# Two chunks ahead of the loop in another order, and the value bias carried by raised rows

**Trace summary.** How to read it: one execution, slowest core, us unless ns; L and a number is a source line. 1 busy time by engine, 2 the same in 40 slices (tenths; PEclk the granted TensorE clock), 3 DMA queues, 4 the chain that set the end, 5 groups by cost and what they waited for, 6 DMA issues and landing times.

```text
span 302.5 us, 5001 instructions
## 1 busy us (share of the span) xinstructions
PE 288.4 (95%) x1567; PEld 241.0 (80%) x1567; DVE 233.3 (77%) x677; ACT 176.5 (58%) x290; POOL 119.4 (39%) x160
## 2 busy tenths in 40 slices
PE   6999798999999999999999999999999999999990
PEld 2688676889887898879888888889887888777990
DVE  4476768976888698976888698976888678758854
ACT  1276824766455835766455834776455834686980
POOL 1444336134733256134743255134733244113702
PEclk9999999999999999999999999999999999999997
DMA  5919100010200001010200001010200011000011
GB/s 149 381 56 362 56 0 2 1 37 2 69 0 7 28 15 55 0 35 0 69 0 16 19 28 42 0 35 0 69 0 0 0 41 28 2 0 0 2 35 40
DMA packets 14848, 12.71 MB, mean 42 GB/s; under 512 B 978, under 2 KB 13140, under 8 KB 14836
## 3 DMA queue, kind: packets, MB, share of 16 engines
q1 hardware_dynamic: 13600, 9.45, 10.1%
q0 software_dynamic: 992, 2.90, 2.9%
q10 hardware_dynamic: 244, 0.20, 0.2%
HBM read 10.44 MB, written 2.10 MB: 41 GB/s over the span
## 4 chain that ended last, share of the span: by engine, by line
PE 87%; DVE 6%; POOL 2%; issue 2%; ACT 2%; DVEq 0%; POOLq 0%
PE bank L410 25%; PE bank L411 25%; PE bank L383 9%; PE bank L393 4%; PE bank L356 2%; PE bank L365 2%; PE bank L369 2%; PE bank L479 2%; PE bank L473 1%; PE bank L401 1%; PE bank L486 1%; PE bank L348 1%; PE bank L315 1%; PE bank L349 1%; PE bank L350 1%
## 5 line engine op out<-in xcount | busy, mean ns | idle before, releaser
L659 ACT ACTIVATE gelu_t<-bank,vec 128x512 f32<-128x512 f32 (+1 forms) x72 | 47.2, 656 | 52.7 <-PE bank L411 52.4
L410 PE MATMUL bank<-h_hi,ffn_hi 128*128 128x512 f32 (+1 forms) x180 | 66.2, 377 | 0.5 <-DVE h_lo L876 0.5
L411 PE MATMUL bank<-h_lo,ffn_hi 128*128 128x512 f32 (+1 forms) x180 | 64.9, 369 | 0.0
L410 PE MATMUL bank<-g_hi,ffn_hi 128*128 128x512 f32 (+1 forms) x144 | 52.0, 371 | 0.0
L411 PE MATMUL bank<-g_lo,ffn_hi 128*128 128x512 f32 (+1 forms) x144 | 51.7, 368 | 0.0
L651 ACT ACTIVATE silu_h<-bank,vec 128x512 f32<-128x512 f32 (+1 forms) x36 | 23.0, 641 | 29.0 <-PE bank L411 29.0
L410 PEld LDWEIGHTS bank<-h_hi,ffn_hi 128*128 128x128 f32 x180 | 33.8, 188 | 7.2 <-issue 1.0
L411 PEld LDWEIGHTS bank<-h_lo,ffn_hi 128*128 128x128 f32 x180 | 33.8, 188 | 5.1
L890 DVE TENSOR_TENSOR h_lo<-gelu_t,h_hi 128x512 fp32r<-128x512 f32 (+1 forms) x36 | 26.7, 759 | 12.8 <-ACT h_hi L661 12.7
L1088 POOL TENSOR_SCALAR h_hi<-silu_h 128x512 fp32r<-128x512 f32 (+1 forms) x36 | 26.1, 725 | 22.0 <-DVE silu_h L870 22.0
L410 PEld LDWEIGHTS bank<-g_hi,ffn_hi 128*128 128x128 f32 x144 | 27.0, 188 | 5.3 <-issue 0.2
(11 more groups left out here) (125 smaller groups left out, 568.3 us busy)
## 6 DMA issues: line engine op xcount, KB each, us to landing
ffn<-in_ffn_w SPq DMA_DIRECT2D x5, 512.0 KB, 9.0
ffn_hi<-in_ffn_w POOLq DMA_DIRECT2D x5, 512.0 KB, 5.6
x_res<-in_x SPq DMA_DIRECT2D x8, 256.0 KB, 2.9
x_in<-in_x SPq DMA_DIRECT2D x7, 256.0 KB, 2.9
out_x<-y_out SPq DMA_DIRECT2D x7, 256.0 KB, 2.4
att<-in_att_w SPq DMA_DIRECT2D x1, 320.0 KB, 4.3
ffn<-in_ffn_w SPq DMA_DIRECT2D x1, 256.0 KB, 9.2
ffn_hi<-in_ffn_w POOLq DMA_DIRECT2D x1, 256.0 KB, 8.6
```

The source lines that it names most:

```text
L410: pe.matmul(ps, ffn_hi[:, w], hi, start=start, stop=False)
L411: return pe.matmul(ps, ffn_hi[:, w], lo, start=False, stop=stop)
L659: act.activation(gelu_t[:, m, s], bank[b0 + m][:, s], ACT.Gelu, scale=col(scale + m))
```

**Old kernel.**

| what | value |
|---|---|
| median of 3 executions | 303.33 us (302.69 to 304.88) |
| the profiled execution | 304.39 us, span 302.5 us |
| TensorE busy | 288.4 us (95%) |
| VectorE busy | 233.3 us (77%) |
| ScalarE busy | 176.5 us (58%) |
| GpSimd busy | 119.4 us (39%) |
| granted clock of TensorE, mean | 0.995 |

**Task.**

```python
def attn(x, ln_g, ln_b, W_h, b_h, W_qk, b_qk, os_gamma, os_beta, rel_emb, W_out, b_out):
    normed = layernorm(x) * ln_g + ln_b              # x: rows of 256 tokens, 128 wide
    v, gate = split(silu(normed @ W_h + b_h))        # 256 each
    qk = silu(normed @ W_qk + b_qk)                  # 128
    quad_q, lin_q, quad_k, lin_k = qk * os_gamma + os_beta
    sim = quad_q @ quad_k.T / 32 + rel_pos_bias(rel_emb) * 128 ** 0.5   # in groups of 32
    quad_out = relu(sim) ** 2 @ v
    lin_out = lin_q @ (lin_k.T @ v / n)
    return (gate * (quad_out + lin_out)) @ W_out + b_out + x
def ffn(x, w1, w2, h1, h2, w3, scales):              # ternary weights, 512 wide
    h = silu(x @ w1) * (x @ w2)
    return gelu(gelu(h @ h1) @ h2) @ w3
x = x + layernorm(attn(layernorm(x)))
x = x + layernorm(ffn(layernorm(x)))
```

**Change tried.** Ahead of the loop:

- The one-hot table and the embedding of the relative bias get 96 rows of zeros, set by GpSimd; each half of the product signals for itself.
- The second chunk's input is loaded second, and its statistics are taken before the weights are scaled.
- Of the idle products, three behind the relative product go, one ahead of the first projection becomes two, and three and five around the transposes of x1_hat become four ahead of the second mix.
- The six column products stand ahead of the first transposes. The second chunk's transposes stand between the halves of the first mix, its qk projection ahead of the first output projection; the transposes of x1_hat stand between the halves of the second mix.
- The weights are rounded and split in two parts, the values' part last.

In all chunks: the transposed normalized rows get 1 added when they are rounded. The values' bias, divided by 128, is added to all rows of their weights; the biases are computed from ln_b - ln_g, and the value projection's fourth product (ones by bias rows) goes.

```diff
-KEEP_BUSY = 1
-WARM_UP = 5, 3
-WAIT_NORM, WAIT_SPLIT = 3, 5
+WARM_UP, WAIT_SPLIT, WAIT_WEIGHTS = 5, 2, 4
...
-        hot = sb("hot", [BUCKETS, GROUP * GROUP])
-        rel = sb("rel", [BUCKETS, 1])
+        hot = sb("hot", [P, GROUP * GROUP])
+        rel = sb("rel", [P, 1])
...
-        lnb_pair = sb("lnb_pair", [P, BR])
-        bias_raw = sb("bias_raw", [BR, HID])
-        bias_sum = sb("bias_sum", [BR, HID])
-        bias_rnd = sb("bias_rnd", [BR, HID], F32R)
-        bias_rows = sb("bias_rows", [P, HID], F32R)
-        ones_r = sb("ones_r", [P, P], F32R)
+        b_less_g = sb("b_less_g", [P, P])
+        bias_raw = sb("bias_raw", [P, HID])
+        bias_sum = sb("bias_sum", [P, HID])
...
             load_residual(0)
+            sp.dma_start(x_in1[:, :, :], x_chunks[1]).then_inc(x1_loaded, 16)
             sp.dma_start(vec[:, :], vectors).then_inc(vec_in, 16)
             sp.dma_start(att[:, 0:WOUT], att_w[:, 0:WOUT]).then_inc(att_in, 16)
             sp.dma_start(ident[:, :], identity).then_inc(ident_in, 16)
-            sp.dma_start(x_in1[:, :, :], x_chunks[1]).then_inc(x1_loaded, 16)
...
                     pe.matmul(ps, xt_lo[:, cols(t)], att_hi[:, w], start=False, stop=False)
-                    pe.matmul(ps, xt_hi[:, cols(t)], att_lo[:, w], start=False, stop=False)
-                    last = pe.matmul(ps, ones_r[:, :], bias_rows[:, :], start=False, stop=True)
+                    last = pe.matmul(ps, xt_hi[:, cols(t)], att_lo[:, w], start=False, stop=True)
...
             pe.wait_ge(consts_set, 1)
-            keep_busy(WARM_UP[0])
+            keep_busy(WARM_UP)
+            pe.wait_ge(hot_padded, 4)
             pe.wait_ge(rel_in, 32)
             for n in range(2):
-                last = pe.matmul(bank[B_REL[n]][0:1, :], rel[:, :], hot[:, n * CHUNK:(n + 1) * CHUNK],
-                                 start=True, stop=True)
-            last.then_inc(rel_ps, 1)
-            keep_busy(WARM_UP[1])
+                pe.matmul(bank[B_REL[n]][0:1, :], rel[:, :], hot[:, n * CHUNK:(n + 1) * CHUNK],
+                          start=True, stop=True).then_inc(rel_ps, 1)
+            pe.wait_ge(att_in, 16)
+            pe.wait_ge(b_less_g_set, 1)
+            for k in range(KH + 1):
+                last = pe.matmul(bank[B_BIAS][:, HID + k:HID + k + 1], att[:, WG + k * P:WG + (k + 1) * P],
+                                 b_less_g[:, 0:1], start=True, stop=True)
+            last.then_inc(bias_ps, 1)
             pe.wait_ge(ident_in, 16)
             turn_x_hat(0)
-            pe.wait_ge(att_in, 16)
-            pe.wait_ge(lnb_set, 1)
-            pe.matmul(bank[B_BIAS][0:BR, 0:HID], lnb_pair[:, :], att[:, WV:WV + HID],
+            pe.matmul(bank[B_BIAS][:, 0:HID], b_less_g[:, :], att[:, WV:WV + HID],
                       start=True, stop=True).then_inc(bias_ps, 1)
-            for k in range(KH + 1):
-                last = pe.matmul(bank[B_BIAS][:, HID + k:HID + k + 1], att[:, WG + k * P:WG + (k + 1) * P],
-                                 col(C_LNB), start=True, stop=True)
-            last.then_inc(bias_ps, 1)
-            keep_busy(KEEP_BUSY)
+            keep_busy(WAIT_SPLIT)
             project_qk(0)
             project_gate(0)
             similarities(0)
-            pe.wait_ge(rel_row_set, 1)
+            pe.wait_ge(rel_row_set, 2)
             linear_scores(0)
-            pe.wait_ge(bias_split, 1)
+            pe.wait_ge(att_split, 2)
             project_v(0)
-            mix(0)
+            mix(0, [0])
             turn_x_hat(1)
+            mix(0, [1])
+            project_qk(1, bank_is_free=True)
             pe.wait_ge(out_w_in, 16)
             project_out(0)
-            project_qk(1, bank_is_free=True)
             project_gate(1, [0])
+            similarities(1)
             project_v(1)
-            similarities(1)
             linear_scores(1)
             project_gate(1, [1])
-            pe.wait_ge(v_set, 3)
+            pe.wait_ge(v_set, 4)
             pe.wait_ge(lo_summed, len(FFN_PIECES))
             pe.matmul(bank[B_SPARE][0:1, 0:len(FFN_PIECES)], ones[:, :], lo_sums[:, :],
                       start=True, stop=True).then_inc(lo_ps, 1)
-            mix(1)
-            keep_busy(WAIT_NORM, B_V[1])
+            keep_busy(WAIT_WEIGHTS, B_V[1])
+            mix(1, [0])
             turn_x1_hat(0)
-            keep_busy(WAIT_SPLIT, B_V[1])
+            mix(1, [1])
...
             def round_x_hat(i):
                 act.wait_ge(xt_ps, i + 1)
-                act.copy(xt_hi[:, :], bank[B_TURN][:, :]).then_inc(xt_hi_set, 1)
+                act.activation(xt_hi[:, :], bank[B_TURN][:, :], ACT.Identity,
+                               bias=ones[:, :]).then_inc(xt_hi_set, 1)
...
-            act.dma_start(rel[:, :], rel_emb).then_inc(rel_in, 16)
-            act.dma_start(hot[:, :], one_hot).then_inc(rel_in, 16)
+            act.dma_start(hot[0:BUCKETS, :], one_hot).then_inc(rel_in, 16)
+            act.dma_start(rel[0:BUCKETS, :], rel_emb).then_inc(rel_in, 16)
             act.wait_ge(consts_set, 1)
 
             act.activation(unused[:, :], ones[:, :], ACT.Silu)
-            for row in (0, GROUP):
-                act.dma_start(bias_raw[row:row + 1, :], bias_v).then_inc(bias_in, 16)
+            act.dma_start(bias_raw[:, :], bias_v.partition_broadcast(P)).then_inc(bias_in, 16)
             act.dma_start(bout[:, :], b_out.partition_broadcast(P)).then_inc(bout_in, 16)
 
-            act.wait_ge(rel_ps, 1)
-            for n in range(2):
-                last = act.mul(rel_row[:, n * CHUNK:(n + 1) * CHUNK], bank[B_REL[n]][0:1, :], float(DIM) ** 0.5)
-            last.then_inc(rel_row_set, 1)
+            def scale_rel_row(n):
+                act.wait_ge(rel_ps, n + 1)
+                act.mul(rel_row[:, n * CHUNK:(n + 1) * CHUNK], bank[B_REL[n]][0:1, :],
+                        float(DIM) ** 0.5).then_inc(rel_row_set, 1)
+            scale_rel_row(0)
             act.wait_ge(att_scaled, 1)
-            act.copy(att_hi[:, :], att_g).then_inc(att_rounded, 1)
+            act.copy(att_hi[:, WG:WOUT], att_g[:, WG:WOUT]).then_inc(att_rounded, 1)
+            scale_rel_row(1)
             round_x_hat(0)
             act.wait_ge(gqk_set, 1)
             activations_qk(0)
+            act.wait_ge(att_scaled, 2)
+            act.copy(att_hi[:, WV:WG], att_g[:, WV:WG]).then_inc(att_rounded, 1)
             linear_heads(0)
             activations_gate(0)
             weigh_other_tile(0)
...
             sum_ffn_low(1)
             round_x_hat(1)
             sum_ffn_low(2)
+            sum_ffn_low(3)
             act.wait_ge(quad_heads, 1)
             activations_qk(1)
             linear_heads(1)
             activations_gate(1, [0])
-            sum_ffn_low(3)
+            sum_ffn_low(4)
             activations_v(1)
-            sum_ffn_low(4)
             weigh_other_tile(1)
+            activations_gate(1, [1])
             sum_ffn_low(5)
-            activations_gate(1, [1])
             round_x1_hat(0)
...
             def low_x_hat(i):
                 dve.wait_ge(xt_hi_set, i + 1)
-                dve.tensor_tensor(xt_lo[:, :], bank[B_TURN][:, :], xt_hi[:, :].bitcast(F32),
-                                  ALU.subtract).then_inc(xt_lo_set, 1)
+                dve.scalar_tensor_tensor(xt_lo[:, :], bank[B_TURN][:, :], 1.0, xt_hi[:, :].bitcast(F32),
+                                         ALU.add, ALU.subtract).then_inc(xt_lo_set, 1)
...
-            def gate_mix(i):
-                for k in range(KH):
+            def gate_mix(i, blocks=range(KH)):
+                for k in blocks:
...
-            dve.memset(ones_r[:, :].bitcast(F32), 1.0)
-            dve.memset(lnb_pair[:, :], 0.0)
-            dve.memset(rel_bias[:, :], MASKED)
-            dve.memset(bias_rows[:, :].bitcast(F32), 0.0)
-            dve.memset(bias_raw[:, :], 0.0).then_inc(consts_set, 1)
+            dve.memset(rel_bias[:, :], MASKED).then_inc(consts_set, 1)
             x_statistics(0)
 
-            dve.wait_ge(consts_set, 1)
             dve.wait_ge(vec_in, 16)
-            for c in (0, GROUP):
-                last = dve.tensor_copy(lnb_pair[:, c:c + 1], col(C_LNB))
-            last.then_inc(lnb_set, 1)
+            dve.tensor_tensor(b_less_g[:, :], col(C_LNB).broadcast_to([P, P]), col(C_LNG).broadcast_to([P, P]),
+                              ALU.subtract).then_inc(b_less_g_set, 1)
+            dve.wait_ge(x1_loaded, 16)
+            for t in range(TILES):
+                last = dve.bn_stats(bn["x"][:, t, :], x_in1[:, t, :])
+            last.then_inc(bn_done["x"], 1)
             dve.wait_ge(att_in, 16)
             dve.tensor_scalar(att_g, att[:, 0:WOUT], col(C_LNG), None, ALU.mult).then_inc(att_scaled, 1)
             x_normalize_twice(0)
+            dve.wait_ge(bn_done["x"], 1)
+            for t in range(TILES):
+                last = dve.bn_aggr(mv["x"][:, t, :], bn["x"][:, t, :])
+            last.then_inc(mv_done["x"], 1)
             dve.wait_ge(att_rounded, 1)
```

(49 more changed lines are left out.)

**Estimate beforehand.** TensorE, busy 288.4 of 302.5 us, was taken to bound the kernel. 4.9 us ahead of the loop plus 2.8 in it made 7.7, less a fifth for VectorE waits 6.3: 297.0 us predicted, range 294.0 to 300.5.

**After the run.** The kernel now needs 1.3% less time.

The changed kernel took 301.1 us (median of 18 executions, 299.93 to 301.8), the kernel before 304.9 us (18, 302.66 to 307.24). The ratio is 0.9868, 95% interval 0.9846 to 0.9891: about 4.0 us faster, outside the forecast range.

What follows compares the result with a forecast made beforehand.

Steps and rivals of the forecast that it cites:

- the 2.8 us for the products removed in the loop: In the loop: four value bias products fewer per chunk, 0.47 us each chunk, 2.8 us over six later chunks.
- the 1.5 us for an earlier first projection: Ahead of the loop: three warming products go and six column products precede the transposes, so the first projection starts 1.5 us earlier.
- a fifth of its whole sum of 7.7 us: Whole kernel: share of the 7.7 us summed gain expected lost to waits on VectorE, leaving 6.3 us.
- The clock's 1.0 us ahead of the loop: Relative bias's product: zero rows count as work, raising TensorE's clock microseconds earlier; 1.0 us counted on projections and relative product.
- The two chunks' bias products, 0.9 us: Ahead of the loop: dropping the value projection's bias products in the first two chunks gives 0.9 us.
- The transposes of x1_hat, 1.5 us: Second mix, ahead of the loop: half the mix moved behind the transposes covers rounding and splitting; 1.5 us.
- The sum ahead of the loop, 4.9 us: Ahead of the loop: first projection 1.5, clock 1.0, bias products 0.9, x1_hat transposes 1.5; later weight loads don't hold it up.
- The way to slower: VectorE's second-chunk statistics and wider bias work delay the mix, loop's freed time becomes weight waits: 305 us; slower, chance 0.02.

**Why the prediction was wrong.**

The direction was right and the size was not: 6.3 us were forecast and about 4.0 measured (ratio 0.9868, 0.9846 to 0.9891). The predicted 297.0 us also started from 303.3 us, the median of three executions of the kernel before; that of 18 is 304.9. Two steps failed above all: the 2.8 us for the products removed in the loop, and the 1.5 us for an earlier first projection.

The main cause of the measured gain, as the traces have it, is the new order of work behind the first chunk's output. From the start of that output (y_att, the attention's result for the first chunk) to the loop's first product the changed kernel takes 11.90 us and the kernel before 15.08: 3.2 of the 3.5 us between the two profiled spans. Four profiles with the new order have 11.90 or 11.91 us in this stretch, whatever was done ahead of it, and four with the old order 15.08, 16.74, 16.75 and 16.75. About 1.2 us of it lie on VectorE's chain, most of it (1.0) because the second chunk's biased similarities and squares stand ahead of the first chunk's norm, while that waits for its root, and no longer among its steps. About 2 us is TensorE's: the transposes of x1_hat (the rows behind the attention, normalized) used to start 2.2 us after their operand, behind the whole second mix and three idle products, and now start 0.2 us after it, between the halves of the mix. No run put this order back alone.

A third part shows in most executions and not in the profile of the kernel before. In three of the four profiles with the old order the granted clock falls to 0.50 during the second mix, which then takes 5.38 us in place of 3.69; in the four with the new order it does not fall there. The three have a mean clock of 0.987 or 0.988, the one without the fall 0.995. Of 19 executions of the kernel before on one chip 13 have 0.986 to 0.988, with a median of 305.9 us, and 6 have 0.994 or 0.995, with 303.7 us. So the usual execution of the kernel before most likely has the fall, and there the new order gains nearer 4.9 us than 3.2. That the order is what keeps the clock up was not tried by itself.

**The loop's 2.8 us: wrong, and the largest error (0.2 us measured).** The prediction took 24 products at 0.12 us off TensorE, since it is busy nearly everywhere, and expected a fifth of its whole sum of 7.7 us to be lost to waits on VectorE (which leaves 6.2 us, where it wrote 6.3). Of the 2.8 us nearly all was lost, and to waits for other engines. With those products alone taken from the kernel before it took 305.94 us, ratio 1.0024 (0.9986 to 1.0062), and an iteration 33.86 us, as before. The products stand beside a second chain of about the same length: the last GELU pair (1.27 us), the loading of ScalarE's table (1.28 us), qk (0.69 us), then z on ScalarE and the linear heads on GpSimd (2.08 us). TensorE's time went into waits for these two: of 0.47 us removed from an iteration 0.23 went ahead of the transposes of z and 0.24 around the linear scores. That they are the limit was tested: with one head operation of 1.04 us left out of GpSimd, the changed kernel's iteration fell from 33.81 to 33.57 us, while the kernel before stayed at 33.83. A busy share near 1 said that TensorE was rarely idle, not that its products bound the iteration: the four bias products filled the time of a wait.

**The clock's 1.0 us ahead of the loop: the mechanism was right, but the change undid it.** The zero rows do raise the clock early: alone, in the kernel before, they gave 0.9928 (0.9894 to 0.9962), 2.2 us, and y_att started 3.0 us earlier. The gain comes with its own variation: in five profiles with zero rows the relative product took 2.23, 2.82, 3.39, 3.57 and 3.57 us by the timelines, and in three without them 3.56 or 3.57 us. In the changed kernel y_att started 0.15 us earlier only. The attention weights landed at 9.76 us in place of 6.12, TensorE stood idle for 2.79 us, and the projections met a clock of 0.50 until about 15.8 us.

**The first projection's earlier start, 1.5 us: wrong by a load that was not looked at.** The prediction counted TensorE's queue and the old end of x_hat (the first chunk's normalized rows), 8.28 us. It passed over two other things in the diff: 256 KB of the second chunk's rows now ahead of the weights, and a bias broadcast to 128 rows beside them. x_hat stands behind the scaling of the weights on VectorE, so it started at 10.25 us in place of 7.17, and the first projection ran at 13.50 us in place of 13.77. Of that the last 0.6 us were the two idle products ahead of it, stepping at the lower clock: its rows were rounded at 12.86 us. With the old order of loads the changed kernel took 299.06 us (ratio 0.9818, 0.9747 to 0.9888) and its loop started 1.8 us earlier; with only the broadcasts later it took 300.53 us and its loop started 0.75 us earlier. Both brought the weights to about 7.5 us. The intervals of these two overlap that of the change; the 1.8 and 0.75 us are read from single traces.

**The two chunks' bias products, 0.9 us: half of it was there, and spent at once.** The first chunk's values took 1.43 us in place of 1.89. The second chunk's transposes (0.44 us), now inside the first mix, took that up, so that of 0.27 us from the earlier projection and 0.46 from the values y_att kept 0.15. Behind the second chunk's products TensorE waits in both kernels (1.13 us before, 1.48 after), so their removal bought nothing that the traces show.

**The transposes of x1_hat, 1.5 us: right, and too small.** Their part gave about 2 us, and the 1.2 us gained on the way to x1_hat were not counted.

The sum ahead of the loop, 4.9 us, was thus missed by 1.6 us (3.3 measured), and the loop's by 2.6. The way to slower, that VectorE's wider bias work delays the mix and the loop's freed time turns into waits, was right in its second half; that took the gain away and cost nothing. The mix was not delayed: the second one started 0.8 us earlier (36.25 us in place of 37.08).

What stays open: what the new order is worth by itself, and whether it is what keeps the clock up in the second mix. The fall there would also explain a part of why the executions before spread over 4.6 us and those after over 1.9.

**What to carry to other kernels.**

Before counting a removed product as gained, follow what the same engine waits for right behind it: if a second chain ends within the time that is removed, the product was filling a wait, and the gain is the distance between the two chains. When a change reorders loads, list for each the first instruction that needs it and look who shares its queue and time: here 256 KB moved one place forward, with a small broadcast beside it, held back the load that everything else needed. Work placed by an earlier operand's time (statistics into a wait for a root, transposes between halves of a long product) gave more than the products removed.

**What the runs showed of the hardware.**

Zero rows, which change no result, changed when TensorE's clock rose. Behind the relative product of 32 rows (3.50 us long) the products stepped at the lower level until about 16 us, in two other profiles until 16.9 and 17.6 us. With 96 rows of zeros the upper level was reached, by the steps, at about 5.6 us (that product then took 2.23 us), 6.5, 8, 9 and 13.8 us, in five profiles of different kernels. After an idle stretch of 2.8 us the granted clock fell to 0.50 while TensorE was already at work again. The granted clock reads 1.00 ahead of the first rise although the products step 0.43 us per 512 columns, the lower level's pace: the steps tell the level where the row does not.
